# ScalarE's root and scaling put behind a slot copy, and the last layer's steps in another order

## The chip, the core and the metric

The kernel runs on one core of a Trainium2 chip. The metric is the device time of one execution in microseconds (us), median of three runs. Five engines take part: PE (TensorE, matmuls into PSUM), DVE (VectorE), ACT (ScalarE), POOL (GpSimd) and SP (SyncE, which issues most of the transfers). Each engine works through its own list of instructions in order; semaphores hold an instruction until others are done. PSUM has eight banks of 128x512 fp32.

## What is computed

The input is 8 images of 32 channels, 64x64. A first stage filters every pixel with a softmax-weighted 3x3 window (the prologue, untouched here). Then four layers follow, each with two 3x3 convolutions, two batch norms and a division in the Fourier domain:

```python
for j in range(K.shape[0]):                      # 4 layers
    z = conv3x3(x, Kj)
    z = relu(batchnorm(z, gamma[j], beta[j]))
    z = conv3x3T(z, Kj)
    x = x + h * z
    x = batchnorm(x, gamma[j], beta[j])          # the second norm
    x = diag_imp_conv_fft(x, Lj, h)              # ifft(fft(x) / (h*|fft(L)|^2 + 1))
```

The second batch norm is an affine map per channel, `small[:, 12:13]` (scale) and `small[:, 13:14]` (bias). The Fourier step is linear, so the kernel runs it on the values ahead of the norm and applies scale and bias to what comes out.

## The kernel before

The images lie in four groups (`bp` 0 to 3) of two images each, each group in four chunks (`c` 0 to 15 over all groups). A step is a tuple such as `("conv1", j, c)`; `layer_steps(j)` lists the steps of layer j once, and every engine walks the same list and issues its own part of each step. So the list sets the order on all engines. Steps with the same name in one layer differ by group:

- `turn` (DVE L1012, four transposes a group) and `fwdW` (PE L1268, then DVE `move_rows` L1022): into frequencies along the width.
- `slot0` (PE L1283 and L1285, DVE L1046) and `slot0c` (PE L1310, ACT `keep_slot0` L674, one copy of 128x64 out of PSUM): the column of frequency zero, apart.
- `fwdH` (PE L1299, DVE `scaled` L1057) and `invH` (PE L1324 or L1327, DVE `move_slots` L1028): along the height and back.
- `invW` (PE L1342) and `back` (DVE `move_back` L1039, two halves of two transposes): back to pixels in `Z0`.
- `affine` (ACT `scale_x`): scale and bias. In layers 0 to 2 group 0 is scaled in `X0` by `scale_first` (ACT L704, four pieces); in layer 3 all groups are scaled out of `Z0` (L692), and the result is stored.

The second norm, step `("norm", j, 2)`, goes over three engines: PE averages the sums (L1241), DVE forms the variance (L944 to L950), ACT takes its square root (`root`, L633), and DVE inverts it and forms scale and bias (L956 to L961), which releases `bn_ready`. DVE's `scale_and_bias` waits for the root in the middle, and what stands behind it on DVE waits too. `conv1` of the next layer, chunk 0, needs three things scaled: the first piece of `X0` by ACT (L704), the first piece of the shifted copy `X2` by DVE (`copied`, L980), and one edge row of `X2` by POOL (`scale_edge`, L501).

The banks are numbered in the order of the list (`number_banks`). A step that fills a bank first waits until the step that had it last is drained; `fwdW` and `invW` take four banks in a row, starting at bank 0 or 4, and PE waits for all four before the first matmul. A bank of `invW` counts as drained by the semaphore `rows_back` of `back`:

```python
def claim(self, n):
    if LAST_USE[n] is not None:
        self.result(LAST_USE[n])
```

The root, as it is called on ACT before:

```python
def root(j, which):
    bk.result(NUMBER["norm", j, which])
    act.wait_ge(means_spread, 2 * j + which)
```

Of the kernel before, what the change touches and what calls it, by code (L numbers as in the profile page):

```python
# [9 lines left out]
BP = B // 2  # L10
# [105 lines left out]
def quarters(stage, j, bp, some=range(Q)):  # L116
    return [(stage, j, bp * Q + q) for q in some]


def fourier(j, bp, what, some=range(Q)):  # L120

    steps = quarters(what, j, bp, some)
    if what == "fwdH":
        steps.append(("scaled", j, bp, *some))
    return steps


def layer_steps(j):

    steps = [("table", j, 0), ("norm", j, 1), ("table", j, 1), ("table", j, 2), ("table", j, 3)]  # L130
    after = {
        1: [("norm", j, 0)],
        6: fourier(j, 0, "fwdW"),
        8: fourier(j, 0, "fwdH") + [("slot0c", j, 0)],
        9: fourier(j, 1, "fwdW"),
        10: fourier(j, 0, "invH"),
        11: fourier(j, 1, "fwdH") + [("slot0c", j, 1)],
        12: fourier(j, 0, "invW") + [("back", j, 0, 0), ("back", j, 0, 1)],
        13: fourier(j, 1, "invH"),
        14: fourier(j, 2, "fwdW"),  # L140
    }
    for c in range(NCH):
        steps.append(("conv2", j, c))
        if c in (8, 11):
            steps.append(("slot0", j, int(c == 11)))
        if c % Q == Q - 1 and c + 1 < NCH:
            steps.append(("turn", j, c // Q, 0))
        if c and c % Q == 0:
            steps.append(("turn", j, c // Q - 1, 1))
        steps += after.get(c, [])  # L150
    if j + 1 == DEPTH:
        return steps + last_steps(j)
    steps += fourier(j, 2, "fwdH", (0, 1)) + [("slot0", j, 2), ("moments", j), ("norm", j, 2)] + fourier(j, 1, "invW")
    steps += quarters("fwdH", j, 2, (2, 3)) + [("affine", j, 0), ("slot0c", j, 2), ("copied", j, 0), ("copied", j, 1)]
    steps += [("back", j, 1, 0), ("back", j, 1, 1), ("copied", j, 2), ("scaled", j, 2, 2, 3), ("turn", j, BP - 1, 0), ("turn", j, BP - 1, 1)]
    rest = {
        1: fourier(j, 2, "invH") + [("affine", j, 1)],
        2: fourier(j, 3, "fwdW"),
        3: fourier(j, 2, "invW") + [("back", j, 2, 0), ("back", j, 2, 1)],
        4: [("slot0", j, 3)] + fourier(j, 3, "fwdH") + [("slot0c", j, 3), ("affine", j, 2)],  # L160
        5: fourier(j, 3, "invH"),
        6: fourier(j, 3, "invW") + [("back", j, 3, 0), ("back", j, 3, 1)],
        7: [("weights", j)],
        8: [("affine", j, 3)],
    }
    for c in range(NCH):
        steps += [("conv1", j + 1, c)] + rest.get(c, [])
    return steps


def last_steps(j):

    steps = [("slot0", j, 2)] + fourier(j, 2, "fwdH") + [("slot0c", j, 2), ("moments", j)]
    steps += [("turn", j, BP - 1, 0), ("turn", j, BP - 1, 1), ("norm", j, 2), ("affine", j, 0)] + fourier(j, 3, "fwdW")
    steps += fourier(j, 2, "invH") + [("slot0", j, 3)] + fourier(j, 3, "fwdH") + [("slot0c", j, 3)]
    steps += fourier(j, 1, "invW") + [("back", j, 1, 0), ("back", j, 1, 1), ("affine", j, 1)]
    steps += fourier(j, 2, "invW") + [("back", j, 2, 0), ("back", j, 2, 1)] + fourier(j, 3, "invH") + fourier(j, 3, "invW")
    return steps + [("affine", j, 2), ("back", j, 3, 0), ("back", j, 3, 1), ("affine", j, 3)]

# [37 lines left out]
def build(nc, x_in, par, w1, b1, w2, b2, cst, sel, idb, out):  # L217
# [3 lines left out]
    with ExitStack() as ctx:  # L221
# [15 lines left out]
        slot0 = rest[:, C * SL:C * SL + 2 * C]  # L237
# [23 lines left out]
        def rows(t, reg, bp, g, n, shift=0, p0=0, p1=128):  # L261

            o = bp * reg + g * GROUP + 2 + 2 * shift
            return t[p0:p1, o:o + n * GROUP].rearrange("p (r w) -> p r w", w=GROUP)[:, :, 0:ROW]
# [262 lines left out]
        def _(act):  # L527
# [96 lines left out]
            def square(j, i):  # L624
                n = NUMBER["table", j, i]
                bk.full(n)
                nc.scalar.activation(squares[:, N * i:N * i + N], bank(n), ACT.Square).then_inc(drained[n % BANKS], 1)
# [4 lines that stand above are left out]
                eps, many = (18, R * R) if which == 1 else (34, 1)  # L632
                nc.scalar.activation(small[:, 23:24], small[:, 17:18], ACT.Sqrt, bias=small[:, eps:eps + 1],  # L633
                                     scale=float(many)).then_inc(std_ready, 1)
# [15 lines left out]
            def relu_pair(j, bp):  # L650
                act.wait_ge(z2_in[bp], 32 * (j + 1))
                norm_relu(bp, 0, CH)
                if bp == 0:
                    norm_relu(bp, CH, CH)
                    norm_relu(bp, 2 * CH, G - 2 * CH)
                else:
                    norm_relu(bp, CH, G - CH)
# [13 lines left out]
            def keep_slot0(j, bp):  # L671
                n = NUMBER["slot0c", j, bp]
                bk.full(n)
                nc.scalar.activation(spec[:, :].rearrange("p (a s) -> p a s", s=SL)[:, :, 0], bank(n)[:, 0:2 * C],  # L674
                                     ACT.Identity).then_inc(drained[n % BANKS], 1)

            def scale_x(j, bp):
                if bp == 0:
                    act.wait_ge(bn_ready, 2 * j + 2)
                    if j + 1 < DEPTH:  # L680
                        scale_first(j)
                        return
                for h in range(2):
                    if j == DEPTH - 1:
                        act.wait_ge(rows_back, 2 * (BP * j + bp) + h + 1)
                        both = Z2[:, bp * REG2:bp * REG2 + 2 * G * W].rearrange("p (b l w) -> p l b w", b=2, w=W)
                        dst = both[:, 2 * CH * h:2 * CH * h + 2 * CH]
                        src = rows(Z0, REG, bp, 2 * CH * h, 2 * CH).rearrange("p g (b w) -> p g b w", b=2)
                    else:
                        act.wait_ge(parts_added, 2 * (BP * j + bp) + h + 1)  # L690
                        dst = src = rows(X0, REG, bp, 2 * CH * h, 2 * CH)
                    nc.scalar.activation(dst, src, ACT.Identity, bias=small[:, 13:14], scale=small[:, 12:13]).then_inc(x_back, 2)  # L692

            def scale_first(j):

                for h in range(2):
                    act.wait_ge(x2_in[0][h], 32 * (j + 2))
                for g, n in ((0, CH), (CH, CH), (2 * CH, 2 * CH)):
                    parts = [(X0, REG, g, n, 0, 128)]
                    if g + n == G:  # L700
                        parts.append((X2, REG2, G, 1, 0, 2 * C))
                    for t, reg, first, many, p0, p1 in parts:
                        z = rows(t, reg, 0, first, many, 0, p0, p1)
                        last = nc.scalar.activation(z, z, ACT.Identity, bias=small[p0:p1, 13:14], scale=small[p0:p1, 12:13])  # L704
                    last.then_inc(x_back, n // CH)

            for j in range(DEPTH):
                for what, *at in layer_steps(j):
                    if (what, at) == ("norm", [j, 1]):
                        root(j, 1)  # L710
                        act.wait_ge(bn_ready, 2 * j + 1)
                        relu_pair(j, 0)
                        for i in range(4):
                            square(j, i)
                        relu_pair(j, 1)
                        relu_pair(j, 2)
                    elif (what, at) == ("norm", [j, 2]):
                        root(j, 2)
                    elif what == "conv2":
                        if at[1] == 3:  # L720
                            relu_pair(j, 3)
                        for c in SUMS.get(at[1], ()):
                            sum_x(j, c)
                    elif what == "slot0c":
                        keep_slot0(*at)
                    elif what == "affine":
                        scale_x(*at)
                    elif what == "conv1":
                        keep_conv1(*at)
# [761 lines left out]
```

## Time and profile before

| | before |
|---|---|
| median of 3 runs | 666.57 us (666.42 to 668.69) |
| the profiled execution, its own time | 666.42 us |
| its span in the profile | 664.6 us |
| PE busy | 619.9 us (93%) |
| DVE busy | 500.2 us (75%) |
| ACT busy | 300.5 us (45%) |
| POOL busy | 236.6 us (36%) |
| chain that ended last | PE 82%, DVE 10%, issue 3% |

The span runs from the first to the last instruction in the records; the 1.8 us between span and time lie outside them. The chain is followed back from the last instruction, at each step to what released it. A busy PE is not PE at its peak: the granted clock, which the windows view gives as a share of 2.4 GHz, is at 1.00 in most of the run and at 0.50 (1.2 GHz) in a few stretches.

### The profile page before, as it was taken

How to read it: one execution, taken by the hardware profiler on the slowest of the kernel's cores; microseconds unless marked ns; L12 is line 12 of the kernel's file. 1: busy time of each engine (PE TensorE's matmuls, PEld its weight loads, DVE VectorE, ACT ScalarE, POOL GpSimd, SP SyncE). 2: the span in 40 equal slices, each digit the busy share in tenths (PEclk: the TensorE clock that was granted, in tenths of full speed). 3: DMA queues.
4: the chain of work that ended last, by engine and by line, in shares of the span. 5: the costliest groups of instructions: out<-in, count | busy, mean ns of one | idle time of the engine just before them, and what ended most of it. 6: DMA issues, size and time to landing. Idle time of an engine off the chain costs nothing.

```text
span 664.6 us, 14557 instructions
## 1 busy us (share of the span) xinstructions
PE 619.9 (93%) x5848; PEld 197.3 (30%) x5848; DVE 500.2 (75%) x946; ACT 300.5 (45%) x518; POOL 236.6 (36%) x183
## 2 busy tenths in 40 slices
PE   6598999999999999999999999999999999999883
PEld 4122333222333222223332232333323223333331
DVE  3679888876688777667887966689879676887674
ACT  1456666663593132237822423297214234941123
POOL 0367766674042452410524422023345220333300
PEclk9798999999999989999999899999999999999986
DMA  9998111113910022286002023940022249000026
GB/s 185 190 157 134 34 34 34 27 40 82 215 37 2 10 57 66 65 211 154 2 1 65 2 65 81 240 109 1 1 65 66 66 103 218 3 1 2 0 66 189
DMA packets 44466, 51.21 MB, mean 77 GB/s; under 512 B 36208, under 2 KB 36336, under 8 KB 42352
## 3 DMA queue, kind: packets, MB, share of 16 engines
q1 hardware_dynamic: 39792, 48.72, 33.4%
q10 hardware_dynamic: 4608, 1.56, 1.4%
q8 instruction: 47, 0.77, 0.5%
q14 instruction: 19, 0.16, 0.1%
HBM read 11.99 MB, written 4.19 MB: 24 GB/s over the span
## 4 chain that ended last, share of the span: by engine, by line
PE 82%; DVE 10%; issue 3%; ACT 1%; DMA 1%; SPq 1%; POOL 0%; DVEq 0%; ACTq 0%; POOLq 0%
PE psum L1118 47%; PE psum L1195 6%; PE psum L1268 5%; PE psum L1342 5%; PE psum L1299 4%; PE psum L1327 3%; DVE work L1022 3%; PE psum L1146 2%; PE psum L1183 2%; PE psum L1324 2%; DVE work L1057 1%; PE psum L1226 1%; PE psum L1228 1%; DVE work L851 1%; DVE spare L851 1%
## 5 line engine op out<-in xcount | busy, mean ns | idle before, releaser
L1118 PE MATMUL psum<-Z,wts 128*32 128x512 f32 x1536 | 173.2, 595 | 0.0
L1118 PE MATMUL psum<-X,wts 128*32 128x512 f32 x1536 | 172.2, 594 | 0.2 <-DMA X<-X 0.2
L492 POOL TENSOR_TENSOR Z<-X 128x512 f32<-128x512 f32 x64 | 80.9, 1286 | 219.5 <-DVE X L998 218.4
L583 ACT ACTIVATE Z<-psum 128x512 f32<-128x512 f32 x64 | 38.2, 597 | 122.5 <-PE psum L1118 111.4
L511 POOL TENSOR_TENSOR X<-Z 128x1024 f32<-128x1024 f32 x24 | 58.1, 2443 | 90.6 <-DVE Z L1039 90.6
L647 ACT ACTIVATE Z<-Z,small 128x512 f32<-128x512 f32 (+4 forms) x92 | 80.3, 922 | 4.5 <-DVE small L961 4.0
L1118 PEld LDWEIGHTS psum<-X,wts 128*32 128x32 f32 x1536 | 46.7, 109 | 111.6 <-issue 104.3
L1118 PEld LDWEIGHTS psum<-Z,wts 128*32 128x32 f32 x1536 | 45.7, 109 | 112.5 <-issue 110.9
L869 DVE BATCH_NORM_STATS2 stats<-Z 128x6 f32<-128x512 f32 x60 | 41.3, 692 | 44.9 <-ACT Z L583 44.5
L668 ACT ACTIVATE work<-X,small 128x512 bf16<-128x512 f32 x64 | 45.5, 713 | 59.2 <-DVE X L998 59.2
L998 DVE SCALAR_TENSOR_TENSOR X<-psum,X 128x512 f32<-128x512 f32 x64 | 43.7, 683 | 24.1 <-PE psum L1118 22.7
L1039 DVE STREAM_TRANSPOSE Z<-psum 128x512 f32<-128x512 f32 x64 | 40.0, 682 | 13.4 <-PE psum L1342 13.4
L1022 DVE STREAM_TRANSPOSE work<-psum 128x512 f32<-128x512 f32 x64 | 39.8, 680 | 11.6 <-PE psum L1268 11.6
L851 DVE TENSOR_TENSOR work<-Z,psum 128x512 f32<-128x512 f32 x52 | 33.5, 679 | 16.7 <-PE psum L1183 16.7
L1057 DVE TENSOR_TENSOR work<-psum,tabT 128x496 f32<-128x496 f32 x64 | 38.6, 657 | 2.6 <-PE psum L1299 2.2
L1195 PE MATMUL psum<-work,cstS 128*32 128x512 f32 x168 | 37.6, 642 | 2.9 <-DVE spare L851 2.7
L674 ACT ACTIVATE work<-psum 128x64 f32<-128x64 f32 x16 | 4.6, 288 | 74.9 <-PE psum L1310 74.9
L1012 DVE STREAM_TRANSPOSE work<-Z 128x512 f32<-128x512 f32 x48 | 31.5, 707 | 5.0 <-POOL Z L492 5.0
L1268 PE MATMUL psum<-work,cstS 32*64 32x512 f32 x384 | 32.7, 630 | 2.0 <-DVE work L1012 2.0
L851 DVE TENSOR_TENSOR spare<-Z,psum 128x512 f32<-128x512 f32 x48 | 30.9, 678 | 4.9 <-PE psum L1183 4.6
L482 POOL TENSOR_TENSOR tabT<-Z,work 128x512 f32<-128x512 f32 x21 | 24.9, 1196 | 25.6 <-PE psum L1195 25.6
L1299 PE MATMUL psum<-work,cstS 64*64 64x496 f32 x256 | 31.7, 603 | 0.5 <-DVE work L1022 0.5
(139 smaller groups left out, 851.6 us busy)
## 6 DMA issues: line engine op xcount, KB each, us to landing
X<-X SPq DMA_DIRECT2D x64, 260.0 KB, 3.8
Z<-Z SPq DMA_DIRECT2D x32, 520.0 KB, 8.7
Z<-x SPq DMA_DIRECT2D x36, 128.0 KB, 4.3
out<-Z SPq DMA_DIRECT2D x12, 256.0 KB, 4.0
parS<-par SPq DMA_DIRECT2D x4, 673.0 KB, 8.5
Z<-x SPq DMA_DIRECT2D x12, 120.0 KB, 5.1
Z<-x ACTq DMA_DIRECT2D x14, 64.0 KB, 4.2
Z<-x SPq DMA_DIRECT2D x14, 64.0 KB, 4.7
```

The source lines that it names most:

```text
L492: nc.gpsimd.tensor_tensor(rows(Z0, REG, bp, CH * (2 * half + i), CH), low, high, op=op)\
L511: nc.gpsimd.tensor_tensor(dst, even, odd, op=op).then_inc(parts_added, 1)
L647: last = nc.scalar.activation(z, z, ACT.Relu, bias=small[p0:p1, 13:14], scale=small[p0:p1, 12:13])
L668: nc.scalar.activation(by_row(rest[:, o:o + N // 2].bitcast(bf16)), xc, ACT.Square, bias=small[:, 26:27], accum_out=sums[:, NCH + c:NCH + ...
L851: nc.vector.tensor_tensor(by_line(product(c, dj, r)), around(c, dj, r), by_line(bank(n)), op=ALU.mult)\
L998: nc.vector.scalar_tensor_tensor(xc, in0=by_row(bank(n)), scalar=STEP, in1=xc, op0=ALU.mult, op1=ALU.add, accum_out=sums[:, c:c + 1]).then ...
L1022: nc.vector.transpose(freqw[:, N * q:N * q + N], src).then_inc(rows_moved, 1)
L1057: nc.vector.tensor_tensor(to, src, tt, op=ALU.mult).then_inc(drained[n % BANKS], 1)
L1118: last = nc.tensor.matmul(out_b[C * r:C * r + C, :], weights[:, o:o + C], rows(src, reg, bp, g, CH, dj - 1), start=(dj == 0), stop=(dj == ...
L1195: last = nc.tensor.matmul(bank(n)[C * r:C * r + C, :], cm(C_STACK, C), product(c, dj, r), start=(dj == 0), stop=(dj == 2), tile_position=( ...
L1268: last = nc.tensor.matmul(bank(first + r)[64 * half:64 * half + 64, :], cstS[k, C_FW + 64 * hi:C_FW + 64 * hi + 64], src[:, hi], start=(hi ...
L1299: last = nc.tensor.matmul(bank(first + x)[half:half + 64, 0:16 * (SL - 1)], cstS[k, C_FH:C_FH + 64], src, start=True, stop=True, tile_posi ...
```

## The change

Two edits, in the list of steps and in ACT's walk over it.

In layers 0 to 2 `("slot0c", j, 2)` stands ahead of `("affine", j, 0)`. In the last layer `invW` of group 1 stands ahead of `norm`, and `back` and `affine` of group 1 directly behind `affine` of group 0 and ahead of `fwdW` of group 3. On ACT the root of the second norm is no longer issued at its own step but at the start of `scale_x(j, 0)`, which is step `("affine", j, 0)`.

```diff
@@ -151,7 +151,7 @@
     steps += fourier(j, 2, "fwdH", (0, 1)) + [("slot0", j, 2), ("moments", j), ("norm", j, 2)] + fourier(j, 1, "invW")
-    steps += quarters("fwdH", j, 2, (2, 3)) + [("affine", j, 0), ("slot0c", j, 2), ("copied", j, 0), ("copied", j, 1)]
+    steps += quarters("fwdH", j, 2, (2, 3)) + [("slot0c", j, 2), ("affine", j, 0), ("copied", j, 0), ("copied", j, 1)]
@@ -171,9 +171,9 @@
     steps = [("slot0", j, 2)] + fourier(j, 2, "fwdH") + [("slot0c", j, 2), ("moments", j)]
-    steps += [("turn", j, BP - 1, 0), ("turn", j, BP - 1, 1), ("norm", j, 2), ("affine", j, 0)] + fourier(j, 3, "fwdW")
-    steps += fourier(j, 2, "invH") + [("slot0", j, 3)] + fourier(j, 3, "fwdH") + [("slot0c", j, 3)]
-    steps += fourier(j, 1, "invW") + [("back", j, 1, 0), ("back", j, 1, 1), ("affine", j, 1)]
+    steps += [("turn", j, BP - 1, 0), ("turn", j, BP - 1, 1)] + fourier(j, 1, "invW") + [("norm", j, 2), ("affine", j, 0)]
+    steps += [("back", j, 1, 0), ("back", j, 1, 1), ("affine", j, 1)] + fourier(j, 3, "fwdW") + fourier(j, 2, "invH")
+    steps += [("slot0", j, 3)] + fourier(j, 3, "fwdH") + [("slot0c", j, 3)]
@@ -676,6 +676,7 @@
             def scale_x(j, bp):
                 if bp == 0:
+                    root(j, 2)
                     act.wait_ge(bn_ready, 2 * j + 2)
@@ -714,8 +715,6 @@
-                    elif (what, at) == ("norm", [j, 2]):
-                        root(j, 2)
```

ACT in layer 0, at the second norm: L668 is the last of the sums of squares, L633 the root, L704 `scale_first`, L674 the copy of `slot0c` of group 2. Before:

```order
L668 ACTIVATE work,sums<-X,small 128x512 [waits x_summed,bank_drained4]
L633 ACTIVATE small<-small 128x1 [waits means_spread,bank_drained0]
L704 ACTIVATE X<-X,small 128x4x128 [waits x2_in0_1,x2_in0_0,bn_ready]
L704 ACTIVATE X<-X,small 128x4x128
L704 ACTIVATE X<-X,small 128x8x128
L704 ACTIVATE X<-X,small 64x128
L674 ACTIVATE work<-psum 128x64 [waits bank_filled2]
```

Now (the added and removed lines shift the numbers, so L704 is L705):

```order
L668 ACTIVATE work,sums<-X,small 128x512 [waits x_summed,bank_drained4]
L674 ACTIVATE work<-psum 128x64 [waits bank_filled2]
L633 ACTIVATE small<-small 128x1 [waits means_spread,bank_drained0]
L705 ACTIVATE X<-X,small 128x4x128 [waits x2_in0_1,x2_in0_0,bn_ready]
L705 ACTIVATE X<-X,small 128x4x128
L705 ACTIVATE X<-X,small 128x8x128
L705 ACTIVATE X<-X,small 64x128
```

The copy, which waits for PE's `slot0c`, has moved ahead of the root and of everything behind it; layers 1 and 2 read the same, and on PE, DVE and POOL nothing moves in these three layers.

PE in the last layer, behind `slot0c` of group 2: L1241 is the norm's average, L1268 `fwdW` of group 3, L1324 `invH`, L1342 `invW` (out of `spare` for groups 1 and 3, out of `work` for group 2). Before:

```order
L1310 MATMUL psum<-work,cstS 64x2x16 x3
L1241 MATMUL psum<-small,cstS 128x2 [waits moments_in,rows_moved]
L1268 MATMUL psum<-work,cstS 64x512 [waits bank_drained2,bank_drained1,bank_drained3,bank_drained0,rows_turned]
L1268 MATMUL psum<-work,cstS 64x512 x15
L1324 MATMUL psum<-work,cstS 128x512 [waits bank_drained3,bank_drained2,bank_drained6,bank_drained5,bank_drained4]
```

Now, the same place (each of these lines is one lower in number):

```order
L1309 MATMUL psum<-work,cstS 64x2x16 x3
L1341 MATMUL psum<-spare,cstS 32x512 [waits bank_drained5,bank_drained6,bank_drained3,bank_drained7,bank_drained2,bank_drained0,bank_drained1]
L1341 MATMUL psum<-spare,cstS 32x512 x15
L1240 MATMUL psum<-small,cstS 128x2 [waits moments_in,bank_drained4]
L1267 MATMUL psum<-work,cstS 64x512 [waits rows_back,rows_turned]
L1267 MATMUL psum<-work,cstS 64x512 x15
```

`invW` of group 1 has come up from behind `slot0c` of group 3, and `fwdW` of group 3, which takes the same four banks (0 to 3) directly after it, now waits for `rows_back`. On DVE the four transposes of `back` for group 1 have come up likewise, from behind the last `scaled` to directly behind the norm (L1038 is L1039 of before, L1021 is L1022):

```order
L960 SCALAR_TENSOR_TENSOR small<-small 128x1 [waits dve_link]
L1038 STREAM_TRANSPOSE Z<-psum 128x2x8x32 [waits bank_filled1,bank_filled0]
L1038 STREAM_TRANSPOSE Z<-psum 128x2x8x32
L1038 STREAM_TRANSPOSE Z<-psum 128x2x8x32 [waits bank_filled3,bank_filled2]
L1038 STREAM_TRANSPOSE Z<-psum 128x2x8x32
L1021 STREAM_TRANSPOSE work<-psum 128x512 [waits bank_filled2,bank_filled3,bank_filled1,bank_filled0]
```

They stand between the norm's last scalar (L960) and `move_rows` of group 3. ACT, in this layer, had `slot0c` of group 2 ahead of the root already.

## Rows read from the trace of the kernel before

**Rows 1.** The page, part 1: busy time, share of the span, instructions.

```profile
PE 619.9 (93%) x5848; PEld 197.3 (30%) x5848; DVE 500.2 (75%) x946; ACT 300.5 (45%) x518; POOL 236.6 (36%) x183
```

**Rows 2.** Timeline, layer 0, second norm: start, duration, engine, line, [idle before <-releaser].

```profile
240.51 0.41 PE L1241 MATMUL psum<-small,cstS 128*128 128x2 f32 x2 [1.07 <-DVE small L919]
240.95 3.47 PE L1342 MATMUL psum<-spare,cstS 64*32 64x512 f32 x32
...
241.84 0.29 ACT L633 ACTIVATE small<-small 128x1 f32<-128x1 f32 x1 [2.61 <-DVE small L950]
...
242.17 0.16 DVE L956 RECIPROCAL small<-small 128x1 f32<-128x1 f32 x1 [0.17 <-ACT small L633]
...
243.14 1.08 DVE L980 TENSOR_SCALAR X<-X,small 128x512 f32<-128x512 f32 x2
243.14 3.04 ACT L704 ACTIVATE X<-X,small 128x512 f32<-128x512 f32 x4 [1.00 <-DVE small L961]
243.21 0.72 POOL L501 TENSOR_SCALAR X<-X,small 64x128 f32<-64x128 f32 x1 [6.83 <-DVE small L961]
...
245.23 0.37 PE L1310 MATMUL psum<-work,cstS 64*64 64x32 f32 x8
245.53 5.36 PE L1118 MATMUL psum<-X,wts 128*32 128x512 f32 x48
```

**Rows 3.** Timeline, layer 2, the same place: PE's `invW`, the next `conv1`.

```profile
498.43 1.95 PE L1342 MATMUL psum<-spare,cstS 64*32 64x512 f32 x32
...
501.59 5.36 PE L1118 MATMUL psum<-X,wts 128*32 128x512 f32 x48
```

**Rows 4.** Waits of PE, 245 to 365 us: who waited, for whom, total, times, longest.

```profile
PE psum L1342 <- issue: 0.7, 1, 0.7
PE psum L1342 <- DVE work L1022: 0.4, 1, 0.4
```

**Rows 5.** Timeline of ACT, last layer: two instructions back to back.

```profile
590.48 0.30 ACT L674 ACTIVATE work<-psum 128x64 f32<-128x64 f32 x1 [4.76 <-PE psum L1310]
590.60 0.71 ACT L668 ACTIVATE work<-X,small 128x512 bf16<-128x512 f32 x1
```

**Rows 6.** Timeline, last layer, from `slot0c` of group 2 to the last stores.

```profile
628.38 0.37 PE L1310 MATMUL psum<-work,cstS 64*64 64x32 f32 x8
...
628.80 0.28 ACT L674 ACTIVATE work<-psum 128x64 f32<-128x64 f32 x1 [1.33 <-PE psum L1310]
...
632.73 3.33 PE L1268 MATMUL psum<-work,cstS 32*64 32x512 f32 x32 [1.95 <-DVE work L1012]
...
634.49 0.22 DVE L961 SCALAR_TENSOR_TENSOR small<-small 128x1 f32<-128x1 f32 x1
...
636.31 2.51 DVE L1022 STREAM_TRANSPOSE work<-psum 128x512 f32<-128x512 f32 x4 [1.60 <-PE psum L1268]
...
641.40 2.42 DVE L1057 TENSOR_TENSOR work<-psum,tabT 128x496 f32<-128x496 f32 x4
...
643.55 1.95 PE L1342 MATMUL psum<-spare,cstS 64*32 64x512 f32 x32 [1.16 <-DVE work L1057]
...
645.65 4.90 DVE L1039 STREAM_TRANSPOSE Z<-psum 128x512 f32<-128x512 f32 x8 [1.83 <-PE psum L1342]
...
650.48 2.47 DVE L1028 STREAM_TRANSPOSE spare<-psum 128x512 f32<-128x512 f32 x4
...
653.09 3.17 PE L1342 MATMUL psum<-spare,cstS 64*32 64x512 f32 x32 [2.24 <-DVE spare L1028]
...
656.36 2.51 DVE L1039 STREAM_TRANSPOSE Z<-psum 128x512 f32<-128x512 f32 x4 [3.42 <-PE psum L1342]
```

**Rows 7.** Windows: stretch, length, busy us of PE, PEld, DVE, ACT, POOL, then granted clock.

```profile
240.90:244.40 3.50, 3.46 (x37) 0.82 (x36) 2.78 (x13) 1.55 (x3) 0.82 (x2) 0.54 0.00 0
...
371.30:375.00 3.70, 3.70 (x40) 1.08 (x28) 3.63 (x8) 3.22 (x5) 2.91 (x3) 0.66 0.01 2
...
632.70:636.05 3.35, 3.33 (x33) 0.94 (x33) 1.56 (x11) 1.55 (x3) 0.00 (x0) 0.58 0.00 0
```

## The prediction, written before the changed kernel ran

> **What bounds the kernel.** I read the busy times first: PE is busy 93% of the span, DVE 75%, ACT 45% [rows 1]. So a wait on PE costs its full length unless PE would have waited anyway a little later. How much such slack there is, PE's waits from layer 0's second norm to layer 1's show: two rows of over 0.2 us, 1.1 us in all over 120 us [rows 4]. The one of 0.4 is a wait for DVE's answer to PE's own matmuls, which moves along when PE is late; so nearly nothing absorbs a late PE. Then I read the timeline at the two places that the change touches: the second norm of layers 0 to 2, and the end of layer 3. Last the windows, for the granted clock, since PE's matmuls take different times for the same work.
>
> At the second norm of layer 0 the reader is to see a race that the norm wins [rows 2]. The average runs on PE at 240.51, then `invW` of group 1 (L1342) keeps PE busy to 244.42, `fwdH` and `slot0c` (L1310) to 245.60, and the next layer's `conv1` follows at once. Beside this, root (241.84), reciprocal (242.17), and the scaling on ACT and DVE (243.14) and on POOL (243.21, ends 243.93) are done well before 245.5. The norm is hidden behind `invW`, `fwdH` and `slot0c`.
>
> **Part 1: `slot0c` ahead of the root, layers 0 to 2.** ACT now waits for PE's `slot0c`, which ends at 245.60, before it takes the root. The cover is gone: the root and all behind it start when PE has nothing left but `conv1`. Behind ACT's wait are queued the root and `scale_first`; behind the root DVE waits in the middle of `scale_and_bias`, with `copied`, `back` of group 1, `scaled` and `turn` behind it, and POOL's edge row. PE needs the first piece of each for `conv1` chunk 0. Step by step from the end of L1310 at 245.60:
> - the copy L674 starts 0.05 later, as in the last layer, where L1310 ends at 628.75 and the copy starts at 628.80 [rows 6];
> - the root follows 0.12 behind the copy's start, the distance of two instructions back to back on ACT [rows 5]: 245.77;
> - root to reciprocal 0.33, reciprocal to scaling 0.97 [rows 2]: ACT and DVE scale from 247.07, POOL from 247.14;
> - POOL's edge row takes 0.72 [rows 2]; ACT's first piece and DVE's first copy are shorter (four pieces in 3.04, two in 1.08): 247.86;
> - PE starts within 0.1 of it: 247.95.
>
> So PE starts `conv1` 2.35 us later. Root, DVE and POOL run 3.9 us later than before; PE itself is 2.35 late, so they are only 1.6 late against PE, and DVE and POOL have idle time to catch up (both under 76% busy). The transfer of group 1's copy, which hangs on `back` and POOL, is needed three convolutions and three Fourier steps later, and I count it as hidden; if that cover were gone it would cost up to those 1.6 us a layer, upper end only. The distances are between engines and don't depend on the layer: three layers, 3 x 2.35 = **7.05 us**.
>
> **The clock.** PE now stands idle for 2.35 us in each of three layers where it stood for nothing. What a pause does, the rows show: after 1.95 us of waiting in the last layer `fwdW` took 3.33 us at a mean clock of 0.58, and after 2.24 us the last `invW` took 3.17 us against 1.95 for the same 32 matmuls at full clock [rows 6, 7]. After the wait of 1.07 us in layer 0, `invW` took 3.47 at 0.54, and PE needed 4.65 us from the start of `invW` to `conv1` [rows 2, 7]; in layer 2, after the same wait, it took 1.95, and 3.16 us to `conv1` [rows 3]. So a low stretch costs 1.2 to 1.5 us, pauses of two us and more had one both times, and pauses of one us not always (layer 1's was followed by one, 0.66 over 3.7 us [rows 7], layer 2's not). I take 1.5 for each of the three new pauses, since a whole convolution stands behind each: 3 x 1.5 = **4.5 us**, bounds 0 and 5.1. The low stretches at the old, shorter waits may come or go as everything is shifted: layer 2's may come (+1.5), layer 1's may go (-1.5). With two of three such waits having one, that is 0.67 x 1.5 - 0.33 x 1.5 = **+0.5**.
>
> **Part 2: the end of layer 3.** What is removed from the late part: `invW` of group 1 on PE and half of the eight transposes of L1039 (4.90 for eight, so 2.45) on DVE. They are put where PE waited, from 628.75 to 632.73 [rows 6]. `invW` of group 1 needs banks that `scaled` of group 2 frees; all four of `scaled` take 2.42, so it starts by 630.2 at the latest, and with 1.95 of matmuls it ends by 632.2, before DVE is through with `turn` at 632.68, and delays nothing there. The norm's scalars still end at 634.71. But now comes `back` of group 1, 2.45 us, to 637.2, and `fwdW` of group 3 has been given the banks of `invW` of group 1 and waits for `rows_back`. It starts at 637.25 and not at 632.73: 4.5 us late. From there the steps are the old ones to the last `scaled` (old end 643.82, now 648.3), if `fwdW` is as slow as it was. Then `invW` of group 2 and its `back`: the old distance of 1.83 gives 650.15, one `back` instead of two ends at 652.65, the moves of `invH` of group 3 (2.47) at 655.1 instead of 652.95. That is 2.15 us later. The last `invW` now waits less: `invH` of group 3 no longer needs the banks that `back` frees, so PE runs it from 650.1 to 653.7 and waits some 1.5 us instead of 2.24. If the clock then holds, the last `invW` takes 1.95 instead of 3.17 and the end is 0.9 late; if not, 2.15. I take the middle, **+1.5 us**; bounds -0.5 (the first `fwdW` at full clock too, which after six us of pause I don't expect) and +3. The last stores follow the last `back` as before; group 1's result is stored earlier, group 2's later, between 655 and 660, just ahead of the last.
>
> On the banks a rule bears. The row shows PE waiting for the transposes that empty the four banks it wants next, with four others in use by nobody. The Trainium skill, in "Perfetto Trace Analysis", section "Matmuls" under "Optimizing Tensor Performance", says that independent groups of matmuls should rotate through different banks, so that emptying one overlaps filling the next; by that rule the new end, where both steps take banks 0 to 3, gives up what it moved, and the trace agrees in that such a fill cannot start before DVE is done.
>
> **Sum.** 666.42 (the profiled execution's own time; the median of the runs is 666.57) + 7.05 + 4.5 + 0.5 + 1.5 = **680.0 us**, slower by 2.0%.
>
> **The rivals.**
> - *The clock holds in most of the new pauses* (place: `conv1` chunk 0 of layers 1 to 3). For it: layer 2's pause, which had no low stretch [rows 3]. Against: both pauses of two us had one. Gives 666.4 + 7.05 + 0 to 1.5 + 1 = 674.5 to 677. Chance 0.2.
> - *More is lost*: the late chain of DVE and POOL (1.6 us a layer against PE) does reach PE again, through the turned rows or through the shifted copy's transfer, or further low stretches follow. Price up to 1.6 a layer: 682.5 to 685. For it: PE waits 0.4 us for L1022 already [rows 4]. Chance 0.13.
> - *Faster*: the end gains more than the three layers lose. DVE has the same work behind 630 us in either order, and stands idle there for 1.60 + 1.83 + 3.42 = 6.85 us [rows 6]. Were `fwdW` of group 3 not held by its banks and all that idle time filled, the end would gain 6.85, and the layers must lose less, that is under 2.28 each instead of 2.35 plus clock. With PE's 1.1 us of later waits taken off each [rows 4] the layers lose 3 x 1.25 = 3.75: 666.4 - 6.85 + 3.75 = 663.3. Against: the order of the list has `fwdW` wait for `rows_back`. Chance 0.03.
> - *No change*: the end gains some 3 us and the layers lose as many. Chance 0.02.
>
> **How the numbers follow.** Forecast case (678 to 682) 0.62, the others as given. The range leaves out the lower part of the first rival and the upper part of the second: 675.5 to 683.5. A difference of 0.5%, 3.3 us, is about what a measurement of this kernel can tell from no change. Slower by more 0.95, within it 0.02, faster 0.03.
>
> **What would show it.** In layers 0 to 2 the root's wait in front of it is ended by the copy, PE shows a wait of about 2.35 us ahead of `conv1`'s first matmul, ended by POOL L501 or ACT, and the granted clock behind it is near 0.5 for some three us. In the last layer PE waits for L1039 ahead of `fwdW` of group 3, about 6 us, and the last `back` ends 1 to 2 us later against `slot0c` of group 2. The prediction is wrong if `conv1` starts right behind `slot0c`, or if PE's later waits shrink by what the new one adds.

## The result, and the profile after

| | before | changed |
|---|---|---|
| median (4 runs each) | 667.21 us | 683.72 us (682.32 to 684.71) |
| ratio, 95% interval | | 1.0244 (1.0212 to 1.0274) |
| profiled execution, span | 664.6 us | 681.7 us |

The four times of before are the three of the table above and one more. The changed kernel is slower by 2.4%. The median lies 3.7 us above the 680.0 that was forecast and 0.2 us above the range (675.5 to 683.5). Its page, part 1, answers to [rows 1]:

```profile
PE 624.1 (92%) x5848; PEld 199.0 (29%) x5848; DVE 501.6 (74%) x946; ACT 299.9 (44%) x518; POOL 236.2 (35%) x183
```

The instructions are the same; PE is busy 4 us longer for the same matmuls, and the rest of the 17 us by which the span grew is time in which PE stands idle. Layer 0 at the second norm answers to [rows 2]: start, duration, engine, line, and in brackets the idle time before it and what ended it.

```profile
244.63 0.35 PE L1240 MATMUL psum<-small,cstS 128*128 128x2 f32 x2 [1.07 <-DVE small L918]
...
245.08 1.95 PE L1341 MATMUL psum<-spare,cstS 64*32 64x512 f32 x32
...
247.84 0.37 PE L1309 MATMUL psum<-work,cstS 64*64 64x32 f32 x8
248.26 0.28 ACT L674 ACTIVATE work<-psum 128x64 f32<-128x64 f32 x1 [4.90 <-PE psum L1309]
248.38 0.28 ACT L633 ACTIVATE small<-small 128x1 f32<-128x1 f32 x1
248.70 0.16 DVE L955 RECIPROCAL small<-small 128x1 f32<-128x1 f32 x1 [2.63 <-ACT small L633]
...
249.67 3.04 ACT L705 ACTIVATE X<-X,small 128x512 f32<-128x512 f32 x4 [1.00 <-DVE small L960]
...
249.74 0.72 POOL L501 TENSOR_SCALAR X<-X,small 64x128 f32<-64x128 f32 x1 [9.23 <-DVE small L960]
...
250.69 6.76 PE L1117 MATMUL psum<-X,wts 128*32 128x512 f32 x48 [2.47 <-ACT X L705]
```

Read the bracket of L955: DVE, which took the root after 0.17 us before, stands 2.63 us for it. Then read the last row: PE waits 2.47 us ahead of `conv1`, where it waited for nothing, and the 48 matmul records take 6.76 us instead of 5.36. The chain that ended last, in order of time (start, duration, what), shows the last link between ACT and PE alone:

```profile
249.67 0.82 ACT X L705
250.49 0.20 issue
```

ACT's first piece takes 0.82 us, and PE starts 0.20 us behind its end. The windows view names the reason for the longer matmuls; behind the seven busy figures of each stretch stands the granted clock:

```profile
248.20:250.70 2.50, 0.03 (x5) 0.04 (x4) 1.86 (x8) 1.44 (x4) 0.72 (x1) 0.89 0.00 0
250.70:254.20 3.50, 3.50 (x20) 1.00 (x24) 3.50 (x7) 2.01 (x3) 3.38 (x3) 0.59 0.00 0
254.20:257.40 3.20, 3.20 (x35) 0.82 (x28) 3.20 (x7) 0.60 (x1) 3.20 (x2) 1.00 0.00 0
```

The end of layer 3 answers to [rows 6]:

```profile
645.52 1.95 PE L1341 MATMUL psum<-spare,cstS 64*32 64x512 f32 x32 [0.58 <-issue]
...
650.81 2.50 DVE L1038 STREAM_TRANSPOSE Z<-psum 128x512 f32<-128x512 f32 x4
...
653.57 3.31 PE L1267 MATMUL psum<-work,cstS 32*64 32x512 f32 x32 [5.78 <-DVE Z L1038]
656.81 3.70 PE L1323 MATMUL psum<-work,cstS 128*128 128x512 f32 x8
657.20 2.51 DVE L1021 STREAM_TRANSPOSE work<-psum 128x512 f32<-128x512 f32 x4 [3.88 <-PE psum L1267]
...
671.40 1.95 PE L1341 MATMUL psum<-spare,cstS 64*32 64x512 f32 x32 [1.56 <-DVE spare L1027]
...
673.50 2.51 DVE L1038 STREAM_TRANSPOSE Z<-psum 128x512 f32<-128x512 f32 x4 [2.25 <-PE psum L1341]
```

`invW` of group 1 runs early, as the edit wants, but `fwdW` of group 3 (L1267) then waits 5.78 us for DVE to empty its banks.

To set the two profiles side by side I cut each span into six stretches by the starts of instructions that every kernel has: to the average of the second norm of layer 0, from there to the same in layer 1, then in layer 2, then to `slot0c` of group 2 in layer 3, then to the last `back`, then to the end. One profile each, all in us:

| stretch | before | changed | end_only | layers_only | root_early | fill_fitted | after_again |
|---|---|---|---|---|---|---|---|
| prologue and layer 0 to the norm | 240.5 | 244.6 | 240.8 | 242.5 | 242.4 | 242.3 | 240.7 |
| norm 0 to norm 1 | 128.6 | 131.0 | 127.4 | 131.5 | 130.1 | 131.4 | 132.5 |
| norm 1 to norm 2 | 128.9 | 132.8 | 127.6 | 133.2 | 128.6 | 129.8 | 133.0 |
| norm 2 to `slot0c` in layer 3 | 130.4 | 136.1 | 131.9 | 136.3 | 133.4 | 132.9 | 136.2 |
| to the last `back` | 28.0 | 28.9 | 29.1 | 27.6 | 30.0 | 29.3 | 30.3 |
| to the end | 8.2 | 8.2 | 8.2 | 8.2 | 8.2 | 8.3 | 8.3 |

So of the 17.1 us between the two profiled spans, 12.1 lie in the three layers, 0.95 in the end, and 4.1 in the first stretch, in which both kernels run the same program.

### The profile page after: what moved, and what is told of

It is laid out like the page before. It is cut to its first block, busy times and chain, and to the rows that moved or that the text cites. A ratio compares the mean times of both kernels' runs of the same rounds, so it can differ in the third digit from the quotient of the medians.

```text
span 681.7 us, 14557 instructions
## 1 busy us (share of the span) xinstructions
PE 624.1 (92%) x5848; PEld 199.0 (29%) x5848; DVE 501.6 (74%) x946; ACT 299.9 (44%) x518; POOL 236.2 (35%) x183
## 4 chain that ended last, share of the span: by engine, by line
PE 81%; DVE 11%; issue 3%; ACT 2%; DMA 1%; SPq 1%; POOL 0%; DVEq 0%; ACTq 0%; POOLq 0%
PE psum L1117 47%; PE psum L1194 6%; PE psum L1267 5%; PE psum L1341 5%; PE psum L1298 4%; PE psum L1326 3%; DVE work L1021 3%; PE psum L1145 3%; PE psum L1182 2%; DVE work L1056 1%; PE psum L1323 1%; PE psum L1225 1%; PE psum L1227 1%; DVE work L850 1%; PE psum L1159 1%
## 5 line engine op out<-in xcount | busy, mean ns | idle before, releaser
L1117 PE MATMUL psum<-X,wts 128*32 128x512 f32 x1536 | 176.7, 608 | 7.5 <-ACT X L705 7.4
L668 ACT ACTIVATE work<-X,small 128x512 bf16<-128x512 f32 x64 | 45.5, 713 | 59.2 <-DVE X L997 59.2
L1021 DVE STREAM_TRANSPOSE work<-psum 128x512 f32<-128x512 f32 x64 | 39.9, 680 | 13.7 <-PE psum L1267 13.7
L1038 DVE STREAM_TRANSPOSE Z<-psum 128x512 f32<-128x512 f32 x64 | 40.1, 682 | 11.9 <-PE psum L1341 11.9
L674 ACT ACTIVATE work<-psum 128x64 f32<-128x64 f32 x16 | 4.6, 290 | 95.0 <-PE psum L1309 95.0
L1194 PE MATMUL psum<-work,cstS 128*32 128x512 f32 x168 | 36.2, 628 | 2.9 <-DVE spare L850 2.7
L1267 PE MATMUL psum<-work,cstS 32*64 32x512 f32 x384 | 32.7, 631 | 5.8 <-DVE Z L1038 5.8
```

The source lines that it names most:

```text
L668: nc.scalar.activation(by_row(rest[:, o:o + N // 2].bitcast(bf16)), xc, ACT.Square, bias=small[:, 26:27], accum_out=sums[:, NCH + c:NCH + ...
L1021: nc.vector.transpose(freqw[:, N * q:N * q + N], src).then_inc(rows_moved, 1)
L1117: last = nc.tensor.matmul(out_b[C * r:C * r + C, :], weights[:, o:o + C], rows(src, reg, bp, g, CH, dj - 1), start=(dj == 0), stop=(dj == ...
L1194: last = nc.tensor.matmul(bank(n)[C * r:C * r + C, :], cm(C_STACK, C), product(c, dj, r), start=(dj == 0), stop=(dj == 2), tile_position=( ...
L1267: last = nc.tensor.matmul(bank(first + r)[64 * half:64 * half + 64, :], cstS[k, C_FW + 64 * hi:C_FW + 64 * hi + 64], src[:, hi], start=(hi ...
```

## The experiments

**1. One half of the change at a time.** layers_only keeps the new order of layers 0 to 2 and takes the old `last_steps`:

```diff
-    steps += [("turn", j, BP - 1, 0), ("turn", j, BP - 1, 1)] + fourier(j, 1, "invW") + [("norm", j, 2), ("affine", j, 0)]
-    steps += [("back", j, 1, 0), ("back", j, 1, 1), ("affine", j, 1)] + fourier(j, 3, "fwdW") + fourier(j, 2, "invH")
-    steps += [("slot0", j, 3)] + fourier(j, 3, "fwdH") + [("slot0c", j, 3)]
+    steps += [("turn", j, BP - 1, 0), ("turn", j, BP - 1, 1), ("norm", j, 2), ("affine", j, 0)] + fourier(j, 3, "fwdW")
+    steps += fourier(j, 2, "invH") + [("slot0", j, 3)] + fourier(j, 3, "fwdH") + [("slot0c", j, 3)]
+    steps += fourier(j, 1, "invW") + [("back", j, 1, 0), ("back", j, 1, 1), ("affine", j, 1)]
```

> The changed kernel with the last layer's steps in their old order. My theory: all of the loss but about 1 us comes from layers 0 to 2, where the root waits for the slot copy: PE pauses 2.5 us ahead of conv1 in each (7.4 us in all), and low-clock stretches behind the pauses cost 1.4 us each; so about 12 us over the kernel before, 678 to 681, and the 4 us by which the prologue of the changed kernel's profiled run was longer is a chance of that run that may or may not show here. Rival: the end of the last layer (PE waits 5.8 us for DVE there) carries a third or more; then this is at most 9 us slower than before, 676.

Measured: 682.9 us, ratio 1.0216 (1.0187 to 1.0245), against 668.74 for the kernel before. The expected 678 to 681 was 2 us low, while the profile's share was right: 13.1 us more in the layers, none at the end. The waits view of this kernel (who waited, for whom, total, times, longest) has the three pauses:

```profile
PE psum L1117 <- ACT X L705: 7.4, 3, 2.5
```

end_only is the other half:

```diff
-    steps += quarters("fwdH", j, 2, (2, 3)) + [("slot0c", j, 2), ("affine", j, 0), ("copied", j, 0), ("copied", j, 1)]
+    steps += quarters("fwdH", j, 2, (2, 3)) + [("affine", j, 0), ("slot0c", j, 2), ("copied", j, 0), ("copied", j, 1)]
```

> The changed kernel with the old order of slot copy, root and scaling in layers 0 to 2; only the last layer's steps stand in the new order. My theory: the wait of 5.8 us on PE is nearly paid back by one back less and one pause less later: 0.9 us slower than before with the last invW at full clock, 2.2 with it at the low clock: 667.5 to 669.5. Rival (the wait for rows_back is paid in full): 4.5 us or more, 671 and up. Second rival, the edit of the end helps: below 666.

Measured: 668.83 us, ratio 1.0009 (0.9983 to 1.0035): no difference that twelve runs tell. Its timeline shows DVE beginning `back` directly behind the norm's last scalar (L960), and PE waiting for it:

```profile
633.75 0.22 DVE L960 SCALAR_TENSOR_TENSOR small<-small 128x1 f32<-128x1 f32 x1
633.89 2.50 DVE L1038 STREAM_TRANSPOSE Z<-psum 128x512 f32<-128x512 f32 x4
636.65 3.45 PE L1267 MATMUL psum<-work,cstS 32*64 32x512 f32 x32 [5.64 <-DVE Z L1038]
```

Yet the stretch from `slot0c` to the last `back` is 29.1 us against 28.0. The wait is nearly paid back, and the rival that wanted 4.5 us in full falls. What the edit of the end truly costs, the interval leaves open between a gain of 1 us and a loss of 2.

**2. Root or copy.** root_early puts the root back at the norm's own step; `slot0c` stays ahead of `affine`.

```diff
                 if bp == 0:
-                    root(j, 2)
                     act.wait_ge(bn_ready, 2 * j + 2)
...
+                    elif (what, at) == ("norm", [j, 2]):
+                        root(j, 2)
```

> The changed kernel with the root back at the norm's own step, ahead of the slot copy; the copy still stands ahead of the scaling in layers 0 to 2. My theory: what costs is that the root, and with it DVE's reciprocal and five small steps, starts only after the copy. With the root early only the copy (0.12 us) and ACT's first piece (0.6 us) are left in the pause, 0.8 to 0.9 us a layer, and low stretches are rare: 2.6 us in the layers and 1 at the end, 669.5 to 672. Rival (it is the copy ahead of the scaling that costs): no better than the changed kernel, 682 and up.

Measured: 674.95 us, ratio 1.01 (1.0073 to 1.0126). The timeline of this kernel, layer 0:

```profile
247.19 0.37 PE L1310 MATMUL psum<-work,cstS 64*64 64x32 f32 x8
247.61 0.28 ACT L674 ACTIVATE work<-psum 128x64 f32<-128x64 f32 x1 [3.63 <-PE psum L1310]
247.73 3.03 ACT L704 ACTIVATE X<-X,small 128x512 f32<-128x512 f32 x4
248.74 3.65 PE L1118 MATMUL psum<-X,wts 128*32 128x512 f32 x32 [1.18 <-issue]
```

The scaling now follows the copy by 0.12 us, and PE waits 1.18 us instead of 2.48. The profile names no releaser for this wait, but PE starts 1.01 us after ACT's first piece does, as in the changed kernel (1.02), and not 0.8 as I expected. So the chain root, reciprocal and small steps is 1.3 us of each pause, and the copy ahead of the scaling the other 1.18, more than the expected 0.9. None of the three pauses of 1.18 us was followed by a low stretch: `conv1` took 5.36 us each time. By the table the three layers took 392.1 us here, 387.9 before and 399.9 in the changed kernel: of the 12 us some 8 come with the root's place and some 4 with the copy ahead of the scaling, so theory and rival both had a part.

The time is 3 us above what I expected. In the profile 0.9 us of that lie in the pauses and 1.0 in the end (30.0 us, with `fwdW` and `invH` at a low clock), and the first stretch, the same program, took 1.9 us more than in the profile of before.

**3. Is it standing still that lowers the clock?** fill_pause and fill_fitted are the changed kernel with matmuls of constants in the pause, 20 (`range(5)`) and 8 (`range(2)`); `conv1` overwrites what they leave in its bank.

```diff
                 if j and c == 0:
+                    n = NUMBER["conv1", j, 0]
+                    bk.claim(n)
+                    for i in range(2):
+                        for r in range(R):
+                            nc.tensor.matmul(bank(n)[C * r:C * r + C, :], cm(C_STACK, C), cstS[:, 0:N],
+                                             start=True, stop=True, tile_position=(0, C * r))
                     pe.wait_ge(edge_scaled, j)
```

> The changed kernel, and PE runs 20 matmuls of constants (five groups of four, 0.43 us a group) into the bank of conv1 chunk 0 during its pause in layers 0 to 2; conv1 overwrites them, nothing else changes. My theory: the clock falls because PE stands still, so with 2.1 of the 2.5 us filled, the 24 and 24 matmuls of the first two convolutions take 5.36 us again and not 6.8 to 7.1: 3 x 1.5 = 4.5 us faster than the changed kernel, some 679. Rival (the low stretch has another cause, such as the half-empty matmuls before it): no gain, 682 to 685.

Measured: 682.02 us, ratio 1.0203 (1.0174 to 1.0231), no gain. The size was mine to blame: each matmul of fp32 counts twice in the records (x40), and 20 take 4.3 us to where `conv1` starts, so they outlast the pause by 1.8 us. But the reason held. PE's timeline in layer 1:

```profile
377.45 4.50 PE L1132 MATMUL psum<-cstS 128*32 128x512 f32 x40
```

The `conv1` behind took 5.34 us in all three layers. What the clock gave back, three times 1.4 to 1.7 us, the filling took again, three times 1.8.

> As fill_pause, but with 8 matmuls in each pause instead of 20: in fill_pause they took 4.3 us at full clock, twice what I had reckoned, and so outlasted the pause by 1.9 us. The 8 take 1.7 us and fit into 2.5. My theory: conv1 starts where it does in the changed kernel and runs at full clock, 5.36 instead of 6.8 to 7.1 us for its first two chunks: 4.5 us faster than the changed kernel. Rival (0.8 us of standing still is enough for a low stretch, as the waits of 1.07 us were in 11 of 18 cases): gain of 0 to 2 us.

Measured: 675.67 us, ratio 1.0113 (1.0076 to 1.0151); the changed kernel on the same chip, after_again, had 681.36. PE's timeline in layer 0:

```profile
247.13 0.37 PE L1315 MATMUL psum<-work,cstS 64*64 64x32 f32 x8
247.44 1.92 PE L1132 MATMUL psum<-cstS 128*32 128x512 f32 x16
249.88 5.36 PE L1117 MATMUL psum<-X,wts 128*32 128x512 f32 x48 [0.52 <-ACT X L705]
```

`conv1` starts 2.44 us behind the start of the filling, as late as without it (2.48), and runs at full clock in three of three layers. The difference of the medians is 5.7 us, of which the `conv1` behind the pauses explain 4.5 (6.73, 6.95 and 6.90 in after_again, less 5.36 each); and in the two profiles the old waits at the norm had three low stretches in after_again and one in fill_fitted, 3.1 us more. That the filling has a part in this isn't shown.

**4. The 4 us in the prologue.** after_again is the changed kernel once more.

> The changed kernel once more, unaltered, to tell chance from effect. My theory: from the norm of layer 0 to the end it takes 437 us again (424 before), 13 us more, and the stretch ahead of it, which both kernels have alike and which took 240.5 to 244.6 us in the six profiles so far, comes out anywhere in these bounds: 680 to 684. Rival (the change itself lengthens the prologue by 4 us): that stretch takes 244 us again and the time is 683 to 685.

Measured: 681.36 us (676.12 to 686.74), ratio 1.0176 (1.0128 to 1.0224). Its prologue took 240.66 us, as in the profile of before: the 4.1 us are not the change's doing. But my 437 us for the rest was low, it took 440.2: layer 0 had a low stretch at its old wait too (+1.5), and the end 30.3 us. Over eleven profiles of ten kernels, alike up to there but for the filling of experiment 6 at its very end, the first stretch took 240.5 to 241.0 five times, 242.3 to 242.6 four times and 244.6 twice. The three levels stand at the first `conv1` already (start 69.0 to 69.3, 70.7 to 71.2 and 73.1 us), and go with the granted clock between 30 and 40 us: 0.70 to 0.74, 0.60 to 0.62, and 0.51 and 0.57. The windows, 25 to 30 and 30 to 40 us, of the changed kernel first and then of after_again:

```profile
25.00:30.00 5.00, 2.36 (x12) 0.53 (x11) 4.90 (x9) 2.68 (x6) 3.05 (x3) 0.50 1.26 202
30.00:40.00 10.00, 7.80 (x46) 1.79 (x48) 6.77 (x12) 4.02 (x9) 4.88 (x5) 0.57 0.98 180
```

```profile
25.00:30.00 5.00, 2.24 (x11) 0.51 (x11) 4.83 (x10) 1.90 (x4) 3.65 (x4) 0.58 1.28 186
30.00:40.00 10.00, 8.59 (x61) 2.25 (x62) 5.88 (x11) 4.57 (x9) 5.18 (x5) 0.70 1.32 194
```

The same program had a granted clock of 0.57 in the one and 0.70 in the other (46 against 61 matmul records in the same 10 us). What decides it I did not find out, nor whether the clock is all of the difference.

**5. Other banks for the end.** end_other_banks is end_only with the norm ahead of `invW` of group 1. That alone deals the banks otherwise, since `fwdW` and `invW` start at bank 0 or 4:

```diff
-    steps += [("turn", j, BP - 1, 0), ("turn", j, BP - 1, 1)] + fourier(j, 1, "invW") + [("norm", j, 2), ("affine", j, 0)]
+    steps += [("turn", j, BP - 1, 0), ("turn", j, BP - 1, 1)] + [("norm", j, 2)] + fourier(j, 1, "invW") + [("affine", j, 0)]
```

> As end_only, but the norm stands ahead of invW of group 1 in the list, so that the banks are dealt otherwise: invW of group 1 on 0 to 3 and fwdW of group 3 on 4 to 7. My theory: fwdW of group 3 no longer waits for back of group 1 and starts some 4.5 us earlier than in end_only; the wait for rows_back passes to invH of group 2, 2.5 us, and the last back comes 1.5 to 2.7 us earlier than before: 0.2 to 0.4% faster than before. Rival (the late part is bound by DVE whatever the banks): as end_only, no difference to before.

Measured: 664.4 us, ratio 0.9955 (0.9935 to 0.9976), faster than before. Its timeline at the end:

```profile
634.10 1.95 PE L1341 MATMUL psum<-spare,cstS 64*32 64x512 f32 x32 [0.25 <-issue]
...
636.06 1.98 PE L1267 MATMUL psum<-work,cstS 32*64 32x512 f32 x32
...
639.11 3.67 PE L1323 MATMUL psum<-work,cstS 128*128 128x512 f32 x8 [1.07 <-DVE Z L1038]
640.13 2.46 DVE L1021 STREAM_TRANSPOSE work<-psum 128x512 f32<-128x512 f32 x4
```

`fwdW` (L1267) runs straight behind `invW` and at full clock, 1.98 us; DVE, busy with `back`, finds it ready and goes on without a gap. The wait passed to `invH` (L1323) is 1.07 us. From `slot0c` to the last `back` it takes 25.0 us, 3 less than before and 4 less than with the change's banks. I had allowed for 2.7: that `fwdW` would keep its clock I had not counted. The rival, a late part bound by DVE whatever the banks, falls.

The edit also moves the norm's average ahead of `invW` on PE, which might itself have helped. It did not, since DVE got to `back` no earlier:

```profile
637.56 0.22 DVE L960 SCALAR_TENSOR_TENSOR small<-small 128x1 f32<-128x1 f32 x1
637.70 2.50 DVE L1038 STREAM_TRANSPOSE Z<-psum 128x512 f32<-128x512 f32 x4
```

With `slot0c` at 631.46 here and at 627.64 in end_only, `back` begins 6.24 and 6.25 us behind it.

**6. The old wait at the norm.** before_fill_norm is the kernel before with four matmuls of constants (0.9 us) in the wait of 1.07 us ahead of the average [rows 2]; the average overwrites them.

```diff
                 bk.claim(n)
+                if which == 2 and j + 1 < DEPTH:
+                    for r in range(R):
+                        nc.tensor.matmul(bank(n)[C * r:C * r + C, :], cm(C_STACK, C), cstS[:, 0:N],
+                                         start=True, stop=True, tile_position=(0, C * r))
```

> The kernel before, and PE runs four matmuls of constants (0.9 us) into the norm's own bank while it waits 1.07 us for the sums at the second norm of layers 0 to 2. My theory: the low stretches in the invW behind this wait (3.1 to 3.6 us instead of 1.95, in 11 of 18 cases so far) are gone in all three layers: 1.5 us each where there was one, 2 to 3 us faster than before in the mean, 0.3 to 0.4%. Rival (they come from the many small matmuls ahead of the wait, not from the wait): no difference, or 0.3 us slower by the filling.

Measured: 664.48 us, ratio 0.9968 (0.9941 to 0.9994). PE's timeline, layer 0:

```profile
239.62 1.06 PE L1238 MATMUL psum<-cstS 128*32 128x512 f32 x8
240.67 0.38 PE L1245 MATMUL psum<-small,cstS 128*128 128x2 f32 x2
241.10 1.95 PE L1346 MATMUL psum<-spare,cstS 64*32 64x512 f32 x32
```

`invW` took 1.95 us in all three layers, and the average came no later. In the nine profiles without this filling it took 2.6 to 3.6 us in 16 of 27 layers.

**7. Both together.** combined has the edits of 5 and 6.

> end_other_banks and the filled waits of before_fill_norm in one kernel: the old order in layers 0 to 2, the norm ahead of invW of group 1 in the last layer, four matmuls of constants at each second norm of layers 0 to 2. My theory: the two gains lie in different places and add up: end_other_banks took 25.0 us from slot0c of group 2 to the last back (28.0 before), and the fillings save 1.5 us in each layer that would have had a low stretch, 2 of 3; together 5 us, 0.7 to 0.8% faster than before, 661 to 662. Rival (a stretch saved at one place comes back at another, as PE's rest moves): no better than either alone, 664.

Measured: 661.1 us, ratio 0.9905 (0.9872 to 0.9938), faster than the kernel before by 0.9% and the best of all that ran; the two gains (0.45% and 0.32%) add up within the interval. Its three `invW` in layers 0 to 2 took 1.95 us each, so six of six with the filling, against 11 of 27 without, and the end from `slot0c` to the last `back` 24.9 us.

## The prediction, point by point

- **The pause.** Forecast 2.35 us a layer, measured 2.47 to 2.48. The 0.12 too little stand in the last step: I let POOL's edge row end last and PE start 0.1 us after it, 0.88 after the scaling's start. It took 1.02, since ACT's first piece, which I had called shorter than POOL's 0.72 us, took 0.82, and PE followed 0.20 behind its end. The four earlier steps (0.05, 0.12, 0.32 to the reciprocal, 0.97 to the scaling) came within 0.01 us of what the rows of before gave.
- **The clock.** Forecast 1.5 us for each new pause, measured 1.40, 1.63 and 1.70; fill_pause and fill_fitted show that it hangs on PE's standing still: with the pause filled, `conv1` kept its clock in six of six. The first rival, that the clock holds, has nothing for it: in nine of nine pauses of 2.5 us (profiles of the changed kernel, layers_only and after_again) it fell.
- **The old waits.** Forecast +0.5. From the start of `invW` to the end of `slot0c` the three layers took 12.6 us before and 12.7 in the changed kernel: layer 0's low stretch went, layer 2's came. So it is +0.1. Which of these waits get one varied from profile to profile: after_again had all three.
- **Slack.** Forecast next to none; the parts above make 12.3 us and the three layers took 12.1 more, so 0.2 was absorbed. That the late `back`, POOL and transfer of group 1 stay hidden held: from the norm of layer 0 on, PE's waits for L1021 are three and 1.3 us in all, against three and 1.2 us (for L1022) before, and `conv1` waits only in the three pauses.
- **The end.** Forecast +1.5, with +0.9 if the last `invW` kept its clock; it did (1.95 us), and the profile has +0.95. `fwdW` began 9.00 us behind `slot0c`'s start against 4.35 before: 4.65 late, forecast 4.5. Of the four other banks, which I had called free, bank 4 held the norm's average; but end_other_banks, where `fwdW` has banks 4 to 7 and the average bank 7, shows it start without a wait, 0.01 us behind `invW`.
- **What missed.** These parts sum to 13.0 us, forecast 13.55; the profiled time was 17.1 above. The term that failed is the sum's first, the base. The 666.42 of the profiled execution of before went with the shortest first stretch of all eleven profiles, 240.5 us, and I took it over unchanged; the changed kernel's profiled run had one of the two longest, 244.6, which is 4.1 us that the sum did not hold. The range was drawn from the unknown costs of the change alone and held nothing for this spread; the later runs of the kernel before went from 664.48 to 671.92. How the first stretch fell out in the other timed runs isn't known, so on which side of the upper end the median came to lie, 0.2 us above it here and 2 us below it in after_again (681.36), is luck. The second rival's band, 682.5 to 685, holds the measured median, but not by its mechanism: neither did DVE's and POOL's lateness reach PE, nor did further low stretches follow in this profile.

## What to carry to other kernels

Queue a short step that one engine takes in the middle of another engine's chain by when its input is ready, not by when its result is used: here a root of 0.3 us, put behind a copy that waits for PE, cost some 8 us in three layers, and the scaling put behind the same copy 4 more. When a step is moved up to fill a gap, look at the buffers it is dealt: the same move lost its gain with one set of banks and gained 0.45% with another. And a wait of PE can cost more than its length; matmuls of constants into a bank that is about to be overwritten, no longer than the wait, kept the clock in nine of nine waits filled so (three of 2.5 us, six of 1.07).

## What was not expected of the hardware

- Waits of PE of 1.07 us, between smaller matmuls, were followed by a stretch partly at 1.2 GHz (granted clock 0.54 over 3.5 us in layer 0 [rows 7]) in 16 of 27 cases and those of 2.5 us in nine of nine, at 1.4 to 1.7 us each; pauses of 1.18 us between `slot0c` and `conv1` (root_early) in none of three. The Trainium skill, in "TensorE: Matmul & The Clock Gate", section "What's actually happening", says that the clock gate knows two levels and that activity releases the throttle; the granted clock of 0.50 and 1.00 and the filled pauses agree.
- The same first stretch, prologue and layer 0, takes about 240.7, 242.4 or 244.6 us from run to run, and the granted clock in it differs with it. That moves the time by up to 0.6%, more than several of the effects looked for here. Only the stretches of the profile told them apart.
